# Shared expert with its weights stationary and 512 tokens moving; second result rows copied by GpSimd

### Which function is being tuned?

```python
def _mlp(x, w_fc, w_proj):
    return jnp.square(jax.nn.relu(x @ w_fc.T)) @ w_proj.T

# _L0_ffn_ref: flat is (2048, 128), E = 8, TOP_K = 2
probs = jax.nn.softmax((flat @ router_w.T).astype(jnp.float32), axis=-1)
topk_p, topk_i = jax.lax.top_k(probs, TOP_K)
...
for e in range(E):
    out = out + _mlp(flat, w_fc[e], w_proj[e]) * combine[:, e:e + 1]
out = out + _mlp(flat, shared_fc, shared_proj)

# reference
x = x + 0.5 * _L0_ffn_ref(_layernorm(x), ...)
x = x + _L0_attn_ref(_layernorm(x), ...)
x = x + 0.5 * _L0_ffn_ref(_layernorm(x), ...)
```

### What does the change do?

The shared expert no longer uses the routed tiles' pipeline. A step now takes one 128-wide quarter of the hidden width and a group of 512 tokens: the weights are the stationary operand, the tokens move, and the hidden product comes out with the hidden unit on the partitions. It needs no transposes before the second product, which is one 512-wide matmul per quarter, accumulated over four. The result of a group is copied by ScalarE, turned to rows by four transposes, and added to `res` in one 512-wide operation. ScalarE's four copies of the normalised rows are gone; GpSimd makes sixteen copies of 128x128 in their place, one after each of the first sixteen sendings. The splitting of the routed experts' weights in the first FFN goes two experts per step in four steps.

```diff
+            def shared_fc(i):
+                g, f_cols = i // FJ, slice(i % FJ * P, (i % FJ + 1) * P)
+                pe.wait_ge(lnT_lo_done, g0 + g + 1)
...
+                wide, cols = bank[i % 2][:], slice(g * COLS, (g + 1) * COLS)
+                w_hi, w_lo = (fc_parts[:, n, 0, f_cols] for n in range(2))
+                nc.tensor.matmul(wide, w_hi, lnT_hi[:, cols], start=True, stop=False)
+                nc.tensor.matmul(wide, w_hi, lnT_lo[:, cols], start=False, stop=False)
+                nc.tensor.matmul(wide, w_lo, lnT_hi[:, cols], start=False, stop=True).then_inc(fc_done, 1)
+
+            def shared_project(i):
+                g, j = i // FJ, i % FJ
+                pe.wait_ge(sq_done, n0 + i + 1)
+                if j == 0 and g0 + g >= 2:
+                    pe.wait_ge(yT_copied, g0 + g - 1)
+                nc.tensor.matmul(bank[4 + g % 2][:], proj_w[:, 0, j * P:(j + 1) * P], sq[:, i % 2, :],
+                                 start=j == 0, stop=j == FJ - 1).then_inc(proj_done, 1)
+
+            def shared_rows(g):
+                pe.wait_ge(yT_copied, g0 + g + 1)
+                if g0 + g >= 2:
+                    pe.wait_ge(shared_added, g0 + g - 1)
+                for b in range(GRP):
+                    last = nc.tensor.transpose(bank[2 + g % 2][:, b * P:(b + 1) * P], y_out[:, b, :], ident[:])
+                last.then_inc(yrows_done, 1)
...
-                if i < NTILES:
+                if i < NS:
+                    shared_fc(i)
+                elif i < NTILES:
                     fc(i, experts[i])
-                if 1 <= i <= NTILES:
+                if 1 <= i <= NS:
+                    shared_project(i - 1)
+                if i >= FJ + 1 and (i - FJ - 1) % FJ == 0 and i <= NS + 1:
+                    shared_rows((i - FJ - 1) // FJ)
+                if NS <= i - 1 < NTILES:
                     squares_transposed(i - 1)
-                if i >= 2:
+                if i - 2 >= NS:
                     project(i - 2, experts[i - 2])
...
+            def shared_columns(g):
+                act.wait_ge(proj_done, n0 + (g + 1) * FJ)
+                if f * NG + g:
+                    act.wait_ge(yrows_done, f * NG + g)
+                nc.scalar.copy(y_out[:].rearrange("p b d -> p (b d)"), bank[4 + g % 2][:]).then_inc(yT_copied, 1)
...
-                if i < NG:
-                    act.wait_ge(ln_done, (2 * f + 1) * NBLK)
-                    nc.scalar.copy(rows[:, 1, i * GRP:(i + 1) * GRP, 0:P], ln[:, i * GRP:(i + 1) * GRP, :])\
-                      .then_inc(ln_copied, 1)
-                elif f == 0 and i < NG + E:
-                    k = i - NG + 1
+                if f == 0 and NG <= i < NG + E // 2:
                     act.wait_ge(w_in[2], 16)
-                    act_weights_high(act, k)
+                    for k in range(2 * (i - NG) + 1, 2 * (i - NG) + 3):
+                        act_weights_high(act, k)
...
                             else:
-                                pool.wait_ge(ln_copied, f * NG + b // GRP + 1)
+                                pool.wait_ge(ln_copied, f * NBLK + b + GRP)
                         nc.gpsimd.indirect_dma_start(slots_dram[f].ap(),
                                                      bass.IndirectOffsetOnAxis(slots[:, n:n + 1], 0),
                                                      rows[:, k, b, :], None, bounds_check=slot_limit,
                                                      oob_is_err=False).then_inc(scattered, 16)
+                        if k == 0:
+                            nc.gpsimd.tensor_copy(rows[:, 1, b, 0:P], ln[:, b, :]).then_inc(ln_copied, 1)
...
-                def add_shared(i):
-                    dve.wait_ge(proj_done, n0 + i + 1)
-                    nc.vector.scalar_tensor_tensor(res[:, i, :], bank[4 + i % 2][:, 0:P], 0.5, res[:, i, :],
-                                                   ALU.mult, ALU.add).then_inc(y_made, 1)
+                def add_shared(g):
+                    dve.wait_ge(yrows_done, f * NG + g + 1)
+                    r = res[:].rearrange("p b d -> p (b d)")[:, g * COLS:(g + 1) * COLS]
+                    nc.vector.scalar_tensor_tensor(r, bank[2 + g % 2][:], 0.5, r, ALU.mult, ALU.add)\
+                      .then_inc(shared_added, 1)
```

More of the change, by code:

```diff
@@ L283, in mk_macaron @@
         y_made = sem("y_made")
+        yT_copied = sem("yT_copied")
+        yrows_done = sem("yrows_done")
+        shared_added = sem("shared_added")
         y_stored = [sem(f"y_stored{n}") for n in range(YBUFS)]
@@ L531, in pe_tiles @@
         def pe_tiles(pe, f):
-            n0 = f * NTILES
+            n0, r0, g0 = f * NTILES, f * NT, f * NG
+            def shared_fc(i):
+                g, f_cols = i // FJ, slice(i % FJ * P, (i % FJ + 1) * P)
+                pe.wait_ge(lnT_lo_done, g0 + g + 1)
+                if f == 0 and i == 0:
+                    pe.wait_ge(w_lo_done, 1)
+                    pe.wait_ge(w_in[1], 16)
+                if n0 + i >= 2:
+                    pe.wait_ge(sq_done, n0 + i - 1)
+                wide, cols = bank[i % 2][:], slice(g * COLS, (g + 1) * COLS)
[17 more added lines that the diff above has]
+                last.then_inc(yrows_done, 1)
             def transposed(q):
@@ L544, in fc @@
             def fc(i, k):
[L545 to L555, removed]
+                pe.wait_ge(tileT_lo_done, f * NQ + tile_q(i) + 1)
+                x_hi, x_lo = (x[:, tile_q(i) % 2, tile_cols(i)] for x in (tileT_hi, tileT_lo))
+                if f == 0 and i == NS:
+                    pe.wait_ge(w_lo_done, E + 1)
+                    pe.wait_ge(proj_in, 16)
+                pe.wait_ge(sq_done, n0 + i - 1)
                 wide = bank[i % 2][:]
@@ L561, in squares_transposed @@
             def squares_transposed(i):
+                t = i - NS
                 pe.wait_ge(sq_done, n0 + i + 1)
-                if n0 + i >= 2:
-                    pe.wait_ge(hidT_done, n0 + i - 1)
+                if t < 2:
+                    pe.wait_ge(shared_added, g0 + NG - 1 + t)
+                else:
+                    pe.wait_ge(hidT_done, r0 + t - 1)
                 for j in range(FJ):
@@ L570, in project @@
             def project(i, k):
-                pe.wait_ge(hidT_done, n0 + i + 1)
-                if n0 + i >= 2:
-                    pe.wait_ge(y_made, n0 + i - 1)
+                t = i - NS
+                pe.wait_ge(hidT_done, r0 + t + 1)
+                if t >= 2:
+                    pe.wait_ge(y_made, r0 + t - 1)
                 for j in range(FJ):
@@ L578, in project @@
                 last.then_inc(proj_done, 1)
-            experts = {i: 0 for i in range(NS)}
+            experts = {}
             for i in range(NTILES + 2):
@@ L651, in rectified @@
                 nc.scalar.activation(relu[:, i % 2, :], bank[i % 2][:], ACT.Relu).then_inc(relu_done, 1)
+            def shared_columns(g):
[3 more added lines that the diff above has]
+                nc.scalar.copy(y_out[:].rearrange("p b d -> p (b d)"), bank[4 + g % 2][:]).then_inc(yT_copied, 1)
             def hidden(i):
-                act.wait_ge(sqT_done, n0 + i + 1)
-                if n0 + i >= 2:
-                    act.wait_ge(proj_done, n0 + i - 1)
+                act.wait_ge(sqT_done, f * NT + i - NS + 1)
+                act.wait_ge(proj_done, n0 + i - 1)
                 nc.scalar.copy(hid_t[:, i % 2, :], bank[2 + i % 2][:]).then_inc(hidT_done, 1)
@@ L661, in weighted @@
                 act.wait_ge(proj_done, n0 + i + 1)
+                if t == 0:
+                    act.wait_ge(yrows_done, (f + 1) * NG)
                 n = f * tiles_of_buf(t % YBUFS) + t // YBUFS
@@ L670, in act_tiles @@
                     rectified(i)
-                if 1 <= i <= NTILES:
+                if i >= FJ and i % FJ == 0 and i <= NS:
+                    shared_columns(i // FJ - 1)
+                if NS <= i - 1 < NTILES:
                     hidden(i - 1)
@@ L1067, in pool_tiles @@
                                                      oob_is_err=False).then_inc(scattered, 16)
+                        if k == 0:
+                            nc.gpsimd.tensor_copy(rows[:, 1, b, 0:P], ln[:, b, :]).then_inc(ln_copied, 1)
                 for t in range(NT):
-                    pool.wait_ge(y_made, f * NTILES + NS + t + 1)
+                    pool.wait_ge(y_made, f * NT + t + 1)
                     nc.gpsimd.indirect_dma_start(y_dram.ap(),
@@ L1287, in squared @@
                     dve.wait_ge(relu_done, n0 + i + 1)
-                    if n0 + i >= 2:
-                        dve.wait_ge(sqT_done, n0 + i - 1)
+                    if i >= NS + 2:
+                        dve.wait_ge(sqT_done, f * NT + i - NS - 1)
+                    elif i >= 2:
+                        dve.wait_ge(proj_done, n0 + i - 1)
                     nc.vector.tensor_tensor(sq[:, i % 2, :], bank[i % 2][:], relu[:, i % 2, :], ALU.mult)\
                       .then_inc(sq_done, 1)
-                def add_shared(i):
```

(12 more changed lines are left out.)

### What does the profiler show before the change?

How to read it: one execution, slowest core, us unless ns; L and a number is a source line. 1 busy time by engine, 2 the same in 40 slices (tenths; PEclk the granted TensorE clock), 3 DMA queues, 4 the chain that set the end, 5 groups by cost and what they waited for, 6 DMA issues and landing times.

```text
span 604.3 us, 11553 instructions
## 1 busy us (share of the span) xinstructions
PE 495.4 (82%) x3534; PEld 443.2 (73%) x3534; DVE 319.5 (53%) x1155; ACT 309.5 (51%) x803; POOL 246.8 (41%) x366
## 2 busy tenths in 40 slices
PE   5498299999913999999999999985758649999960
PEld 5387199999901689999999999972548649999960
DVE  4755144344427467777777777751863314344413
ACT  3565157777710454555455545534545316777740
POOL 3177504444410224455455545541037722354440
PEclk9998789999975999999999999997959959999995
DMA  9961251000069000000000000000001160000008
GB/s 180 234 222 50 81 132 33 31 28 31 24 170 141 1 1 2 2 2 2 2 1 2 1 2 1 2 1 2 1 18 55 54 179 25 28 31 28 32 16 206
DMA packets 41176, 31.00 MB, mean 51 GB/s; under 512 B 3838, under 2 KB 36741, under 8 KB 41120
## 3 DMA queue, kind: packets, MB, share of 16 engines
q1 hardware_dynamic: 36576, 21.80, 16.0%
q0 software_dynamic: 4544, 8.47, 4.3%
HBM read 15.55 MB, written 15.61 MB: 52 GB/s over the span
## 4 chain that ended last, share of the span: by engine, by line
PE 65%; POOL 12%; issue 5%; DVE 5%; ACT 5%; DMA 5%; SPq 1%; DVEq 0%; ACTq 0%; POOLq 0%
PE bank L943 22%; PE bank L576 12%; POOL slots_dram L1064 10%; PE bank L566 6%; PE bank L557 3%; PE bank L559 3%; PE bank L558 3%; PE bank L864 2%; PE bank L843 2%; PE bank L845 2%; DMA stage<-y_dram 2%; PE bank L540 2%; ACT rows L618 2%; ACT sq L888 1%; PE bank L504 1%
## 5 line engine op out<-in xcount | busy, mean ns | idle before, releaser
L1290 DVE TENSOR_TENSOR sq<-bank,relu 128x512 f32<-128x512 f32 x110 | 76.1, 692 | 111.5 <-ACT relu L651 110.1
L1070 POOL DMA_INDIRECT y_dram<-y_out,stage x78 | 75.7, 970 | 122.3 <-ACT y_out L665 118.8
L576 PE MATMUL bank<-proj_w,hid_t 128*128 (+1 forms) x880 | 118.8, 280 | 0.0
L576 PEld LDWEIGHTS bank<-proj_w,hid_t 128*128 128x128 f32 x880 | 109.7, 196 | 0.0
L651 ACT ACTIVATE relu<-bank 128x512 f32<-128x512 f32 x110 | 65.7, 597 | 64.8 <-PE bank L559 63.0
L1064 POOL DMA_INDIRECT slots_dram<-rows,slots x64 | 64.2, 1003 | 77.9 <-DVE slots L460 59.0
L566 PE MATMUL bank<-ident,sq 128*128 128x128 f32 x440 | 68.8, 281 | 0.4
L566 PEld LDWEIGHTS bank<-ident,sq 128*128 128x128 f32 x440 | 56.5, 144 | 17.1 <-DVE sq L1290 2.3
L657 ACT COPY hid_t<-bank 128x512 f32<-128x512 f32 x110 | 63.8, 580 | 3.1 <-PE bank L566 2.7
L938 POOL TENSOR_TENSOR sq<-sq,last_rows 128x128 f32<-128x128 f32 x48 | 21.9, 456 | 86.4 <-DVE sq L919 86.4
L888 ACT ACTIVATE sq<-bank,b_sb 128x128 f32<-128x128 f32 x48 | 17.7, 368 | 47.1 <-PE bank L943 45.0
(11 more groups left out here) (243 smaller groups left out, 1308.7 us busy)
## 6 DMA issues: line engine op xcount, KB each, us to landing
slots_dram<-pad SPq DMA_DIRECT2D x2, 2535.0 KB, 19.8
stage<-slots_dram SPq DMA_DIRECT2D x18, 260.0 KB, 5.3
stage<-y_dram SPq DMA_DIRECT2D x16, 256.0 KB, 5.0
stage<-experts SPq DMA_DIRECT2D x1, 2048.0 KB, 14.7
proj_w<-experts SPq DMA_DIRECT2D x1, 2048.0 KB, 20.5
y_dram<-y_out,stage POOLq DMA_INDIRECT x78, 2.2
res<-x SPq DMA_DIRECT2D x4, 256.0 KB, 4.0
slots_dram<-rows,slots POOLq DMA_INDIRECT x64
```

The costliest lines, as they stand in the source:

```text
L576: last = nc.tensor.matmul(bank[4 + i % 2][:, 0:P], hid_t[:, i % 2, f_cols], proj_w[:, k, f_cols], start=j == 0, stop=j == FJ - 1)
L1070: nc.gpsimd.indirect_dma_start(y_dram.ap(), bass.IndirectOffsetOnAxis(tiles[:, t, P:P + 1].bitcast(U32), 0), y_out[:, t % YBUFS, :], None, ...
L1290: nc.vector.tensor_tensor(sq[:, i % 2, :], bank[i % 2][:], relu[:, i % 2, :], ALU.mult)\
```

### What were the times without the change?

| quantity | before |
|---|---|
| time, median of 3 | 604.46 us (604.43 to 604.8) |
| the profiled execution's own time | 606.04 us |
| span of its profile | 604.3 us |
| mean granted TensorE clock | 0.923 of full |
| busy: TensorE | 495.4 us, 82% |
| busy: VectorE | 319.5 us, 53% |
| busy: ScalarE | 309.5 us, 51% |
| busy: GpSimd | 246.8 us, 41% |
| share of the chain that ended last: TensorE | 65% |
| share of that chain: GpSimd, the sendings into the table (L1064) | 10% |

### What was expected?

The prediction took GpSimd's chain of sendings to bound the kernel while each FFN's table is filled. Its sum was 604.5 + 9.6 (copies) - 2.0 (less shared work on TensorE) = 612.1 us; it predicted 612.0 us, range 603.5 to 615.0.

### What happened to the run time?

Change in run time: +0.5%.

| kernel | median, us | ratio to before |
|---|---|---|
| before | 604.86 (604.43 to 606.82, 10 runs) | 1 |
| changed | 608.21 (606.76 to 609.75, 10 runs) | 1.005, 95% interval 1.0034 to 1.0065 |

The change makes the kernel 3.35 us slower. The profiled execution of the changed kernel took 608.6 us, with a span of 606.7 us; the one of before took 606.04 us with a span of 604.3 us, 1.2 us over its kernel's median. So the two profiles lie 2.4 us apart in span, the medians 3.35 us.

The account below looks back on a forecast made before the run.

Parts of the forecast that it names:

- its sum: Whole kernel: 604.5 us before, plus 9.6 us for copies, less 2.0 us coming back, gives 612.1 us.
- TensorE and the shared expert do not set the end while the table is filled: Table filling, both FFNs: TensorE idles 11.7 us before the first routed rows; shared-expert savings only lengthen that.
- A copy takes 0.29 us and comes wholly on top, at 0.30 us with its start: 32 copies, 9.6 us: GpSimd between sendings: sixteen copies per FFN at 0.30 us each add 4.8 us per FFN, 9.6 us in all.
- a tail of the first: GpSimd between sendings: the 0.30 us behind a sending looks like its own tail, so a copy comes on top.
- the other reading, that part of each copy hides: GpSimd between sendings: if half of each copy hides, the time is 607.3 us; no separate chance given.
- 2.0 us come back behind the first rows, 1.0 us per FFN: TensorE between the first routed tiles: less shared work remains, about 1.0 us less per FFN, 2.0 us in all.
- The 1.91 us: TensorE between the first routed tiles, kernel before: second products of two shared tiles, put at 1.91 us.
- one of these and four transposes: TensorE between the first routed tiles, new kernel: one 512-wide second product and four transposes, about 1.0 us less per FFN.

### Why was the prediction wrong?

The forecast was 612.0 us (603.5 to 615.0) with 0.78 on slower. The direction and the range held: 608.21 us. The size did not: 7.6 us slower was forecast by its sum and 3.35 us were measured.

**The main cause of the slower time is the sixteen small copies per FFN on GpSimd.** They stand between indirect DMAs (the sendings of rows into the table) that follow each other on the path which decides when the first routed rows arrive. With the row copies back on ScalarE, four per FFN, and the rest of the change kept, the kernel took 602.57 us, 5.6 us less than the changed kernel and 2.2 us less than the kernel before (604.75 us beside it). With only the copies moved to GpSimd and the old shared expert kept it took 610.75 us, 6.0 us more than before. In the second FFN of both traces with the GpSimd copies the sendings follow every 1.45 us while copies stand between them, and every 1.28 us otherwise; the first FFN, where some operations on GpSimd were stretched, adds the same to within 0.2 us (2.9 us from first to last sending against 2.7).

1. *TensorE and the shared expert do not set the end while the table is filled.* Right. TensorE's idle time ahead of the first rows grew from 11.7 to 16.3 us in the first FFN; the saving in the shared expert's own steps went into it, beside the later arrival.

2. *A copy takes 0.29 us and comes wholly on top, at 0.30 us with its start: 32 copies, 9.6 us.* This is the step that failed: a term of the sum, put at 0.30 us per copy, that measured 0.17. The length was right (median 298 ns), but the 0.30 us gap between two sendings was taken for a tail of the first, which the copy would have to wait out. In the trace the copy begins right as the sending's span ends, and the gap ahead of the next sending shrinks to 0.17 us. So a copy costs 0.17 us: 32 x 0.17 = 5.4 us by spacing, 5.6 to 6.0 us in the times. What is done in the part of the gap that goes is not shown. The forecast named the other reading, that part of each copy hides, at 607.3 us, and gave it too little weight. A memset of 128x1, 0.12 us long, between two sendings cost nothing at all (1.28 us start to start with it and without), which a gap that is wholly a tail would not allow.

3. *2.0 us come back behind the first rows, 1.0 us per FFN.* About right in the times: with the copies on GpSimd in both, the rest of the change is worth 610.75 - 608.21 = 2.5 us, and with the copies on ScalarE in both 604.75 - 602.57 = 2.2 us. The reason was named rightly (shared work that stands behind the wait for the rows in TensorE's order), but the size was luck, since its terms were misread and miscounted. The 1.91 us were taken for the second products of two tiles; they are those of one, for the page of the kernel before counts eight such records for each of its 110 tiles:

```profile
L576 PE MATMUL bank<-proj_w,hid_t 128*128 (+1 forms) x880 | 118.8, 280 | 0.0
```

   And one 512-wide second product of the changed kernel took the same 1.91 us at the low clock in its first FFN, so that one of these and four transposes, as the forecast counted them for the new kernel, would have given back nothing. What gives time back is that the wait stands in step 13 of the steps 0 to 15: behind it were three sets of four transposes and four second products, and now there are four transposes and three second products. With the wait moved behind step 15 the changed kernel took 606.71 us, 1.5 us less, which shows that work behind the wait costs time, though less than its own length.

4. *The sum.* 9.6 - 2.0 = 7.6 us was forecast; 5.6 to 6.0 less 2.2 to 2.5 gives 3.1 to 3.8 us, and 3.35 us were measured. Nearly the whole miss is the cost of a copy.

In the two profiles the second FFN gained more behind the first rows (2.2 us) than the first (1.5 us). That goes with the granted clock, and it is no steady gain of the second FFN. In the six stretches of three traces in which TensorE has the new shared expert's program behind the rows, first rows to the start of the last result's sending took 91.10 to 92.49 us, in the order in which the clock rose. The shortest is that of the second FFN with the copies on ScalarE, the longest that of the second FFN with the same program and extra GpSimd operations before the rows arrive. Their second and third 2.5 us behind the arrival (start and end, length, busy us of PE, PEld, DVE, ACT and POOL, granted clock, DMA share, GB/s):

```profile
493.07:495.57 2.50, 2.50 (x8) 1.16 (x7) 0.72 (x2) 1.13 (x2) 0.00 (x0) 0.91 1.17 301
495.57:498.07 2.50, 2.50 (x9) 1.24 (x7) 1.36 (x2) 1.19 (x2) 0.00 (x0) 1.00 1.05 267
```

```profile
496.00:498.50 2.50, 2.50 (x5) 1.27 (x5) 0.69 (x1) 0.53 (x1) 0.00 (x0) 0.50 1.02 259
498.50:501.00 2.50, 2.50 (x7) 1.41 (x7) 0.69 (x1) 0.69 (x2) 0.00 (x0) 0.78 1.04 270
```

An estimate from these rows: 0.91 and 1.00 against 0.50 and 0.78 over 2.5 us each is 1.6 us of work at full clock; the stretches differ by 1.39 us. With the old shared expert the four stretches took 93.54 to 93.87 us, all at 0.50 in the second 2.5 us. At the same clock, 0.50 and then 0.87, the old took 93.79 us and the new 92.28 us.

What stays open: why the clock rises sooner in one stretch than in another, and whether the new program makes an early rise more likely. Nor was it tried whether the copies would cost less as four of 128x512, or nothing at all ahead of the first sending. There was room for them there: in the changed kernel ScalarE had written the last rows at 22.5 us and GpSimd first sent at 28.31 us, having waited for the table's places (in the second FFN 443.1 and 448.77 us).

### What carries over to other kernels?

A saving on engines that wait for something else is worth only what of their work stands behind that wait; look up in the program where the wait itself stands, since here it stood three steps of the shared expert ahead of where the routed work begins. Before work is moved to the engine whose instructions follow each other on the path, price it by start-to-start spacing: neither the operation's own length nor zero is right, and one small test with a tiny operation between two instructions tells how much of the gap is free. When a change bundles a gain with a cost, as here 2.2 to 2.5 us against 5.6 to 6.0 us, the two halves are to be timed apart: with the new shared expert but ScalarE's copies the kernel took 602.57 us, faster than before and faster than with the whole change.

### What did the runs show that was not expected?

- Between two indirect DMAs on GpSimd lies a gap of 0.30 us, of which 0.11 to 0.14 us can be filled for nothing; 0.16 to 0.19 us stayed with every operation that was put there.
- GpSimd copies have little to gain from being narrow: 0.25 us for 128x64, 0.30 us for 128x128; on the path, 0.11 and 0.17 us. Two of 128x128 one behind the other took 0.54 us together, though each has a span of 0.30.
- In the first FFN copies beside VectorE's splitting of the weights took up to 0.78 us instead of 0.30. The timeline of the changed kernel, GpSimd and then VectorE:

```profile
43.93 0.78 POOL L1114 COPY rows<-rows 128x128 f32<-128x128 f32 x1
44.88 1.23 POOL L1109 DMA_INDIRECT slots_dram<-rows,slots  x1 [0.17 <-issue]
```

```profile
43.88 1.37 DVE L1313 TENSOR_TENSOR fc_parts<-stage,fc_parts 128x512 fp32r<-128x512 f32 x2
```

  The VectorE operations read two operands from SBUF. In the Trainium skill, the page "SBUF — State Buffer", section "SBUF: two separate sides", says that such an operation and a GpSimd operation that reads SBUF share a port pair as an exclusive lock, so that one blocks the other. The copy's 0.48 us more agrees with that: it began some 0.64 us before the first of the two subtractions, some 0.69 us long, should be over, and ended 0.14 us behind that end. The sendings of the kernel before do the same. Between 40 and 62 us five of them took longer than 0.97 us, 1.19 to 1.47, and each of the five began while such a subtraction ran:

```profile
43.66 1.47 POOL L1064 DMA_INDIRECT slots_dram<-rows,slots  x1 [0.30 <-issue]
```

```profile
43.61 0.68 DVE L1266 TENSOR_TENSOR fc_parts<-stage,fc_parts 128x512 fp32r<-128x512 f32 x1
```

  It did not decide the case: in the second FFN, which has no splitting, first to last sending grew by 2.7 us, in the first by 2.9.
- Less TensorE work right after the arrival went with a clock that stayed at half for longer. With the wait moved behind step 15 TensorE was busy for only 1.11 of the first 2.5 us, and the third 2.5 us had a mean granted clock of 0.50 in the first FFN and 0.61 in the second. In the ten stretches of the other five traces TensorE was busy throughout, and the third 2.5 us had 0.78 to 1.00.
